# Graph layer kernel: the kernel row's scale from its norm, squared and summed by ScalarE, beside VectorE's next language product

## The chip, the cores and the metric

The kernel runs on 1 core of one Trainium2 chip. The metric is the device time of one execution in microseconds (us), the median of the runs shown.

## The reference

Two layers act on x (8 sequences, 1024 rows, 512 wide). The first, a recurrence over the 1024 rows, is not touched by the change. The second, for each sequence of the batch, is this:

```python
h = jnp.maximum(_layernorm(x), 0.0)
z_l, z_g, v = h @ W_lang.T, h @ W_grav.T, h @ W_V.T
zn = z_l / jnp.maximum(norm(z_l), EPS)
A_l = jnp.maximum(zn @ zn.T, 0.0) * not_eye
d2 = jnp.maximum(sq + sq.T - 2.0 * (z_g @ z_g.T), 0.0)
A_g = jnp.exp(-d2 / (2.0 * sigma * sigma)) * not_eye
K_l = _row_stochastic_causal(A_l, adj)      # times adj, rows divided by their sums
K_g = _row_stochastic_causal(A_g, adj)
K = w_l * K_l + (1.0 - w_l) * K_g
out = x + (K @ v) @ W_O.T
```

K is 1024 x 1024 for each of the 8 sequences, and is made in 8 row blocks of 128 rows.

## The kernel before

The program has three parts one after the other: the weights' preparation, the recurrence (`step`, until about 5250 us) and the graph layer, which the change touches. The graph layer is a loop over b, the 8 sequences, which the prediction calls batches. TensorE (PE), ScalarE (ACT), VectorE (DVE) and SyncE (SP) each have their own instruction list, written by hand; semaphores tie them. W_O is folded into W_V ahead of the loop. Every product is made of three float16 products (high and low parts, `PART_PAIRS`), so each operand is split: ScalarE writes the high part, VectorE the low one.

In each batch TensorE first makes z_g, z_l, v and the transposes of z. Then it goes through the 8 row blocks i (0 to 7), and this is the place of the change. Its order for block i is:

- `sims(1, i+1)`: gravity products of the next block, then i+1 transposes of earlier blocks (L1209)
- in block 0 only, `sims(0, 1)`: language products of block 1
- `transpose(i)`: 8 transposes of the scaled K (L1217), which wait for `K_ready`
- `sims(0, i+2)`: language products of the block after next; they wait for `above_copied`, since they write the two banks that ScalarE's `keep_above` reads
- `apply(i)`: K times v, 24 matmuls (L1106, operands KT and v), which wait for `KT_done`

VectorE's order for block i is:

- `grav_add(i)` (L1017, L1020), which waits for `sim_g`, then `lang_coef(i)` (L1010 to L1012)
- `transposed(i-1)`: the low part of the transposed K, KT_lo (L1057), which releases `apply(i-1)`
- `grav_adj(i)` (L1027 to L1034)
- `kernel_rows(i)`: K = SUM_G * A_g + A_l (L1040), its largest absolute value (L1043), the scale and its reciprocal (L1045, L1047), K times the reciprocal (L1048, `K_ready`), the scale for the output (L1049)
- `lang(i+1)`: the language product of the next block (L1004), which reads TensorE's `sims(0, i+1)` and writes the same A_l; it sets `l_used`
- `out_rows(i-1)` for i of 1 and more (L1066), which waits until TensorE has done `apply(i-1)`
- work on the next batch's rows: statistics in blocks 0 and 1 (L930), `row_means` in block 2, `normal_row` in block 3 (L944)

ScalarE's order for block i is: KT_hi of block i-1 (L828), exp of the gravity row (L839), A_l times its coefficient (L841, `l_scaled`), and `keep_above(i+1)` (L832), which waits for `l_used` of lang(i+1).

Of the kernel before, what the change touches and what calls it, by code (L numbers as in the profile page):

```python
# [8 lines left out]
BF16 = mybir.dt.bfloat16  # L9
# [4 lines left out]
P = 128  # L14
# [15 lines left out]
START, DMA_START = 1, 16  # L30
EXP_MASK = 0x7F800000
RSQRT_SEED = float(0x5F3759DF)


def rsqrt_pieces(dve, link, settle, x, y, t):
# [25 lines left out]
def build(nc, x, adj, b1, W2, b2, W_lang, W_grav, W_V, W_O, gate_logit, log_sigma, out):  # L61
    ctx = ExitStack()
    with ctx:
        x1 = nc.dram_tensor("x1", (B, T, D), F32, kind="Internal").ap()

        def sb(stack, name, shape, dt=F32):
            return stack.enter_context(nc.sbuf_tensor(name, shape, dt))

        def sem(name):
            return ctx.enter_context(nc.semaphore(name))  # L70
# [583 lines left out]
        with ExitStack() as tmp:  # L654
# [19 lines left out]
            coef = sb(tmp, "coef", [P, 4])  # L674
            SUM_L, SUM_G, SUM_BELOW = coef[:, 0:1], coef[:, 1:2], coef[:, 2:3]
            biggest = sb(tmp, "biggest", [P, 2])
            out_scale = sb(tmp, "out_scale", [P, 2])
            gate = sb(tmp, "gate", [P, 8])
            WL, WG, INV_SIGMA2 = gate[:, 2:3], gate[:, 3:4], gate[:, 4:5]
# [21 lines left out]
            sim_l, sim_g, l_used, g_used = sem("sim_l"), sem("sim_g"), sem("l_used"), sem("g_used")  # L701
            above_copied, g_added, exp_done = sem("above_copied"), sem("g_added"), sem("exp_done")
            coef_l, l_scaled = sem("coef_l"), sem("l_scaled")
            K_ready, KT_ps, KT_hi, KT_done = sem("K_ready"), sem("KT_ps"), sem("KT_hi"), sem("KT_done")
            o_ps, o_done, out_scaled = sem("o_ps"), sem("o_done"), sem("out_scaled")
            vlink, adjm_in, adjm_done = sem("vlink"), sem("adjm_in"), sem("adjm_done")
# [2 lines left out]
            Z_DOWN = 1.0 / D  # L709
            SIM_SCALE = float(1 << 14)  # L710
            K_TOP = float(1 << 14)
            SMALLEST = 1e-34

            two_banks = [psum[:, 2 * z:2 * z + 2, :].rearrange("p a c -> p (a c)") for z in range(2)]
            gauss = rows_g[:, :, :].rearrange("p n d -> p (n d)")
# [68 lines left out]
            @block.scalar  # L784
            def _(act):
                act.wait_ge(g_in, 32)

                nc.scalar.activation(gate[:, 2:3], gate[:, 0:1], ACT.Exp, scale=-1.0).then_inc(gexp, 1)
                nc.scalar.activation(gate[:, 4:5], gate[:, 1:2], ACT.Exp).then_inc(gexp, 1)
                def hT_first(n, i):  # L790
                    act.wait_ge(hT_ps, n * 8 + i + 1)
                    nc.scalar.activation(hT[0][:, i % 4, (i // 4) * 512:(i // 4) * 512 + 512], bank[i % 4][:, :],
                                         ACT.Relu).then_inc(hT_hi, 1)

                for i in range(8):
                    hT_first(0, i)
                with act.Fori(0, B) as b:
                    for n in range(2 * NT):

                        act.wait_ge(z_ps, b * (2 * NT) + n + 1)  # L800
                        z, r = (1, n) if n < NT else (0, n - NT)
                        ps = bank[z_bank(n)]
                        nc.scalar.activation((rows_l, rows_g)[z][:, r, :], ps[:, :], ACT.Copy,
                                             scale=Z_DOWN).then_inc(z_copied, 1)
                        nc.scalar.activation(ps[:, :], ps[:, :], ACT.Square, scale=Z_DOWN,
                                             accum_out=ss[:, z, r:r + 1]).then_inc(z_squared, 1)

                    def v_first(i):
                        act.wait_ge(v_ps, b * NT + i + 1)
                        nc.scalar.activation(v[0][:, i, :], bank[v_bank(i)][:, :], ACT.Copy,  # L810
                                             scale=Z_DOWN).then_inc(v_hi, 1)

                    def zT_first(n):
                        act.wait_ge(zT_ps, b * 16 + n + 1)
                        z = 1 if n < 8 else 0
                        nc.scalar.activation(zT[z][0][:, n % 4, (n % 8 // 4) * 512:(n % 8 // 4) * 512 + 512],
                                             bank[zt_bank(n)][:, :], ACT.Copy).then_inc(zT_hi, 1)

                    for i in range(NT):
                        v_first(i)  # L820
                        zT_first(2 * i)
                        zT_first(2 * i + 1)

                    def transposed(i):

                        for q in range(2):
                            act.wait_ge(KT_ps, b * (2 * NT) + 2 * i + q + 1)
                            nc.scalar.activation(KT[0][:, q * 512:q * 512 + 512], bank[4 + q], ACT.Copy).then_inc(KT_hi, 1)  # L828

                    def keep_above(j):  # L830
                        act.wait_ge(l_used, b * NT + (j + 1 + START))
                        nc.scalar.activation(above_row(j), two_banks[0][:, (j + 1) * P:], ACT.Copy).then_inc(above_copied, 1)  # L832

                    keep_above(0)
                    for i in range(NT):
                        if i:
                            transposed(i - 1)
                        act.wait_ge(g_added, b * NT + i + 1)
                        nc.scalar.activation(gauss_row(i), gauss_row(i), ACT.Exp, scale=EXP_SCALE).then_inc(exp_done, 1)  # L839
                        act.wait_ge(coef_l, b * NT + i + 1)  # L840
                        nc.scalar.activation(A[0][:, :], A[0][:, :], ACT.Copy, scale=SUM_L).then_inc(l_scaled, 1)  # L841
                        if i + 1 < NT - 1:
                            keep_above(i + 1)
                    for i in range(4):
                        hT_first(b + 1, i)
                    transposed(NT - 1)
                    for i in range(4, 8):
                        hT_first(b + 1, i)

            @block.vector  # L850
            def _(dve):
# [20 lines left out]
                                                 ALU.mult, ALU.add))  # L872
                    link(nc.vector.tensor_scalar(isc[:, which].bitcast(I32), e, float(-(14 << 23)), None, ALU.add))

                for semaphore in (K_ready, KT_done, o_done, l_used):
                    dve.sem_inc(semaphore, START)
                for semaphore in o_out:
                    dve.sem_inc(semaphore, DMA_START)
# [84 lines left out]
                with dve.Fori(0, B) as b:  # L963
# [72 lines left out]
                    def kernel_rows(i):  # L1036

                        dve.wait_ge(KT_done, b * (2 * NT) + (2 * i + START))
                        dve.wait_ge(l_scaled, b * NT + i + 1)
                        link(nc.vector.scalar_tensor_tensor(K[:, :], A[1][:, :], SUM_G, A[0][:, :],  # L1040
                                                            ALU.mult, ALU.add))

                        link(nc.vector.tensor_reduce(biggest[:, 0:1], K[:, :], AX.X, ALU.max,  # L1043
                                                     apply_absolute_value=True))
                        link(nc.vector.tensor_scalar(biggest[:, 0:1], biggest[:, 0:1], 1.0 / K_TOP, SMALLEST,  # L1045
                                                     ALU.mult, ALU.max))
                        link(nc.vector.reciprocal(biggest[:, 1:2], biggest[:, 0:1]))  # L1047
                        nc.vector.tensor_scalar(K[:, :], K[:, :], biggest[:, 1:2], None, ALU.mult).then_inc(K_ready, 1)  # L1048
                        nc.vector.tensor_tensor(out_scale[:, i % 2:i % 2 + 1], biggest[:, 0:1], OUT_INV,  # L1049
                                                ALU.mult).then_inc(out_scaled, 1)  # L1050
# [7 lines left out]
                                                    ALU.subtract).then_inc(KT_done, 1)  # L1058

                    def out_rows(i):  # L1060
                        dve.wait_ge(out_scaled, b * NT + i + 1)
                        dve.wait_ge(xr_in[i % 2], (b * (NT // 2) + i // 2 + 1) * 16)

                        dve.wait_ge(o_out[i % 2], (b * (NT // 2) + i // 2) * 16 + DMA_START)
                        dve.wait_ge(o_ps, b * NT + i + 1)
                        nc.vector.scalar_tensor_tensor(o[:, i % 2, :], bank[6 + i % 2][:, :],  # L1066
                                                       out_scale[:, i % 2:i % 2 + 1], xr[:, i % 2, :],
                                                       ALU.mult, ALU.add).then_inc(o_done, 1)

                    for i in range(NT):  # L1070
                        grav_add(i)
                        if i == 0:
                            lang(0)
                        lang_coef(i)
                        if i:
                            transposed(i - 1)
                        grav_adj(i)
                        kernel_rows(i)
                        if i + 1 < NT:
                            lang(i + 1)  # L1080
                            if i:
                                out_rows(i - 1)
                        if i < 2:
                            for j in range(4 * i, 4 * i + 4):
                                row_stats(b + 1, j)
                        elif i == 2:
                            row_means()
                        elif i == 3:
                            for j in range(NT):
                                normal_row(j)  # L1090
# [182 lines left out]
```

## Time and profile before

| | us |
|---|---|
| median of 3 runs | 6850.31 (6847.86 to 6861.11) |
| the profiled execution, its own time | 6852.74 |
| its span | 6850.1 |
| PE busy | 6256.5 (91%) |
| DVE busy | 4767.3 (70%) |
| ACT busy | 2640.5 (39%) |

The recurrence takes the first three quarters. The graph layer's eight batches begin, by TensorE's first `sims` of each, at 5404.80, 5592.02, 5779.05, 5970.06, 6161.12, 6352.30, 6543.16 and 6731.93 us: 187 us apart at first, 191 later. Busy shares over the whole span say little on a stage of 8 blocks in which three engines wait for one another; there it is read from the timeline which wait ends last.

### The profile page before, as it was taken

To read this page: it belongs to the slowest core of one execution; us is meant where nothing else is said; L and a number is where in the kernel's file an instruction comes from. 1 tells how busy PE (TensorE), PEld (TensorE's weight loads), DVE (VectorE), ACT (ScalarE), POOL (GpSimd) and SP (SyncE) were. 2 spreads that over 40 slices of the span, in tenths; PEclk is the share of its full clock that TensorE was granted. 3 is DMA by queue.
4 is the path that set the end of the run, shared out by engine and by line. 5 is a ranking of instruction groups with operands and counts; after the bars stand their busy time and mean duration, and the time that the engine had idled before them with its cause. 6 is when DMAs were issued, how large, how long until landed. Compare 5 with 4: busy or idle time off the path is not lost. (4 is left out here: it accounts for less than half of the span.)

```text
span 6850.1 us, 352617 instructions
## 1 busy us (share of the span) xinstructions
PE 6256.5 (91%) x146088; PEld 5027.3 (73%) x146088; DVE 4767.3 (70%) x26672; ACT 2640.5 (39%) x11293; POOL 240.4 (4%) x1035
## 2 busy tenths in 40 slices
PE   5999999999999999999999999999997899999999
PEld 4888888888888888888888888888885455555555
DVE  6777777777777777777777777777775666566666
ACT  1444444444444444444444444444442333333333
POOL 0000000000000000000000000000000000000000
PEclk6555555555555555555555555555555999999999
DMA  1000000000000000000000000000002011101111
GB/s 63 4 22 4 22 4 22 4 22 4 22 22 4 22 4 22 4 22 4 22 4 22 4 22 4 22 22 4 22 4 73 22 35 35 35 29 35 38 38 35
DMA packets 64639, 141.33 MB, mean 21 GB/s; under 512 B 7360, under 2 KB 7360, under 8 KB 63168
## 3 DMA queue, kind: packets, MB, share of 16 engines
q1 hardware_dynamic: 63168, 119.57, 5.6%
q8 instruction: 1185, 19.42, 1.2%
q14 instruction: 286, 2.34, 0.1%
HBM read 85.99 MB, written 33.55 MB: 17 GB/s over the span
## 5 line engine op out<-in xcount | busy, mean ns | idle before, releaser
L559 PEld LDWEIGHTS psum<-mem,w1m_hi 128*128 128x128 f16 x32768 | 1838.2, 104 | 508.1 <-DVE mem L398 453.1
L559 PEld LDWEIGHTS psum<-hid,w2t_hi 128*128 128x128 f16 x32768 | 1853.0, 104 | 425.1 <-DVE hid L501 409.1
L559 PE MATMUL psum<-mem,w1m_hi 128*128 128x24 bf16 x32768 | 1938.4, 182 | 238.5 <-DVE mem L398 186.0
L559 PE MATMUL psum<-hid,w2t_hi 128*128 128x24 bf16 x32768 | 1986.9, 182 | 149.3 <-DVE hid L501 53.7
L559 PE MATMUL psum<-hid,w2t_lo 128*128 128x24 bf16 x32768 | 1966.2, 181 | 2.7 <-issue 2.6
L559 PE MATMUL psum<-mem,w1m_lo 128*128 128x24 bf16 x32768 | 1917.7, 181 | 0.0
L559 PEld LDWEIGHTS psum<-hid,w2t_lo 128*128 128x128 f16 x32768 | 1877.0, 105 | 3.3 <-issue 3.0
L559 PEld LDWEIGHTS psum<-mem,w1m_lo 128*128 128x128 f16 x32768 | 1850.2, 105 | 0.0
L338 ACT ACTIVATE hid<-pre_sum 128x16 f32<-128x16 f32 x4096 | 794.8, 216 | 1097.4 <-DVE pre_sum L494 1065.3
L494 DVE TENSOR_REDUCE pre_sum<-psum 128x16 f32<-128x64 f32 x4096 | 804.8, 222 | 421.3 <-PE psum L559 397.9
L501 DVE TENSOR_TENSOR hid<-hid 128x16 f32<-128x16 f32 x8192 | 951.1, 170 | 2.1
L367 DVE TENSOR_REDUCE prod<-psum 128x16 f32<-128x64 f32 x2048 | 453.1, 221 | 714.6 <-PE psum L559 714.4
L355 ACT ACTIVATE factors<-prod 128x16 f32<-128x16 f32 x2048 | 458.8, 224 | 1167.0 <-DVE prod L367 1039.3
L358 ACT ACTIVATE mem<-new 128x16 f32<-128x16 f32 x2048 | 457.5, 223 | 664.5 <-DVE new L374 664.5
L578 PE MATMUL psum<-tok_hi,w1t_lo 128*128 128x128 f16 x2056 | 644.2, 313 | 0.0
L578 PE MATMUL psum<-tok_lo,w1t_hi 128*128 128x128 f16 x2056 | 644.2, 313 | 0.0
L374 DVE TENSOR_TENSOR_SCAN new<-factors,addends 128x48 f32<-128x48 f32 x2048 | 527.8, 258 | 130.1
L578 PE MATMUL psum<-tok_hi,w1t_hi 128*128 128x128 f16 x2056 | 549.3, 267 | 1.0 <-DVE pre L484 1.0
L381 DVE TENSOR_TENSOR addends<-prod,new 128x32 f32<-128x32 f32 x2048 | 394.4, 193 | 35.1
L392 DVE TENSOR_TENSOR mem<-new 128x16 f32<-128x16 f32 x2048 | 369.3, 180 | 71.1
L301 POOL COPY hist<-new 128x32 f32 x1024 | 238.1, 233 | 4971.5 <-DVE addends L530 4971.5
L398 DVE TENSOR_TENSOR mem<-mem 128x16 f32<-128x16 f32 x2048 | 350.4, 171 | 35.4
(210 smaller groups left out, 6999.1 us busy)
## 6 DMA issues: line engine op xcount, KB each, us to landing
xa<-in_x SPq DMA_DIRECT2D x72, 256.0 KB, 4.6
rows_l<-x SPq DMA_DIRECT2D x9, 2048.0 KB, 8.8
xc<-in_x SPq DMA_DIRECT2D x64, 256.0 KB, 4.2
x<-xo SPq DMA_DIRECT2D x64, 256.0 KB, 3.5
xr<-x SPq DMA_DIRECT2D x64, 256.0 KB, 2.7
out<-o SPq DMA_DIRECT2D x64, 256.0 KB, 2.1
adj_sb<-in_adj SPq DMA_DIRECT2D x1, 4096.0 KB, 13.3
adj_m<-in_adj SPq DMA_DIRECT2D x1, 4096.0 KB, 21.0
```

Source lines behind the costliest of these rows:

```text
L338: nc.scalar.activation(hid[:, GT * g:GT * g + GT, 0, :], pre_sum[:, GT * g:GT * g + GT, :], ACT.Gelu, scale=inv_s12).then_inc(gelu_ready[g ...
L355: nc.scalar.activation(factors[:, 2 * h:2 * h + 2, :, 1], prod[:, 2 * h:2 * h + 2, :], ACT.Tanh, scale=half_inv_s2).then_inc(operands_read ...
L358: nc.scalar.activation(mem[:, 2 * h:2 * h + 2, 0, :], new[:, 2 * h:2 * h + 2, :, NEW], ACT.Copy).then_inc(mem_ready[h], 1)
L367: nc.vector.tensor_reduce(prod[:, 2 * h:2 * h + 2, :], p_ps[h].rearrange("p m s b -> p m b s"), AX.X, ALU.add).then_inc(psum_read[h], 1)
L374: nc.vector.tensor_tensor_scan(flat(new, k), flat(factors, k), flat(addends, k), 0.0, ALU.mult, ALU.add).then_inc(mem_new[h], 1)
L381: nc.vector.tensor_tensor(addends[:, k, :, 0:2], prod[:, k, :].unsqueeze(3).to_broadcast([P, 2, B, 2]), new[:, k, :, NEW].unsqueeze(3).to_ ...
L392: nc.vector.tensor_tensor(mem[:, k, 1, :], new[:, k, :, NEW], new_hi[:, k, :], ALU.subtract).then_inc(mem_r1[h], 1)
L398: nc.vector.tensor_tensor(mem[:, k, 2, :], mem[:, k, 1, :], mem_hi[:, k, 1, :], ALU.subtract).then_inc(mem_ready[h], 1)
L494: nc.vector.tensor_reduce(pre_sum[:, GT * g:GT * g + GT, :], y_ps[g].rearrange("p m s b -> p m b s"), AX.X, ALU.add).then_inc(ysum_ready[g ...
L501: nc.vector.tensor_tensor(hid[:, k, i + 1, :], hid[:, k, i, :], hid_hi[:, k, i, :], ALU.subtract).then_inc((hid_r1, hid_ready)[i][g], 1)
L559: last = nc.tensor.matmul(banks[m // per][:, at:at + W], w[i][:, k, m * P:(m + 1) * P], parts[:, k, :, :], start=first and m % per == 0 an ...
L578: last = nc.tensor.matmul(bank[6 + half][:, at:at + FW // 2], w1t[w][:, k, m * P:(m + 1) * P], tok[x][:, k, half * FW + at:half * FW + at ...
```

## The change

The largest absolute value of a row of K is no longer taken. VectorE makes K and signals `K_raw`; ScalarE squares K (the squares go to a bfloat16 tile that nobody reads) and sums along the row into `biggest[:, 0:1]`; meanwhile VectorE does `lang(i+1)`; then VectorE takes a rough square root of the sum with two integer-style operations, and goes on as before: scale, reciprocal, K times it, output scale. The divisor of a row is thus its approximate norm and no longer its largest element; the output scale undoes either. In block 7 there is no `lang`.

```diff
+SQRT_SEED = float(0x1FBD1DF5)
...
+            squares = sb(tmp, "squares", [P, T], BF16)
...
-            SMALLEST = 1e-34
+            SMALLEST = 1e-18
...
                         nc.scalar.activation(A[0][:, :], A[0][:, :], ACT.Copy, scale=SUM_L).then_inc(l_scaled, 1)
+                        act.wait_ge(K_raw, b * NT + i + 1)
+                        nc.scalar.activation(squares[:, :], K[:, :], ACT.Square,
+                                             accum_out=biggest[:, 0:1]).then_inc(K_squared, 1)
                         if i + 1 < NT - 1:
                             keep_above(i + 1)
...
-                        link(nc.vector.scalar_tensor_tensor(K[:, :], A[1][:, :], SUM_G, A[0][:, :],
-                                                            ALU.mult, ALU.add))
-
-                        link(nc.vector.tensor_reduce(biggest[:, 0:1], K[:, :], AX.X, ALU.max,
-                                                     apply_absolute_value=True))
+                        dve.wait_ge(out_scaled, b * NT + (i + START))
+                        nc.vector.scalar_tensor_tensor(K[:, :], A[1][:, :], SUM_G, A[0][:, :],
+                                                       ALU.mult, ALU.add).then_inc(K_raw, 1)
+
+                    def row_scale(i):
+
+                        dve.wait_ge(K_squared, b * NT + i + 1)
+                        norm = biggest[:, 0:1].bitcast(I32)
+                        link(nc.vector.tensor_single_scalar(norm, norm, 1, ALU.logical_shift_right))
+                        link(nc.vector.tensor_scalar(norm, norm, 1.0, SQRT_SEED, ALU.mult, ALU.add))
                         link(nc.vector.tensor_scalar(biggest[:, 0:1], biggest[:, 0:1], 1.0 / K_TOP, SMALLEST,
                                                      ALU.mult, ALU.max))
...
                         if i + 1 < NT:
+                            dve.wait_ge(K_raw, b * NT + i + 1)
                             lang(i + 1)
-                            if i:
-                                out_rows(i - 1)
+                        row_scale(i)
+                        if i and i + 1 < NT:
+                            out_rows(i - 1)
```

The order of VectorE in block 0, before. `biggest` is the row's largest value, `K` the kernel row, `A_l` what `lang` writes; a row that is not there holds a register instruction.

```order
L1040 SCALAR_TENSOR_TENSOR K<-A_g,coef,A_l 128x1024 [waits l_scaled,KT_done,vlink]
L1043 TENSOR_REDUCE biggest<-K 128x1 [waits vlink]
L1045 TENSOR_SCALAR biggest<-biggest 128x1 [waits vlink]
L1047 RECIPROCAL biggest<-biggest 128x1 [waits vlink]
L1048 TENSOR_SCALAR K<-K,biggest 128x1024 [waits vlink]
L1049 TENSOR_TENSOR out_scale<-biggest,g_consts 128x1
L1004 SCALAR_TENSOR_TENSOR A_l,coef<-psum,adj_m 128x1024 [waits sim_l]
```

The same place in the changed kernel, whose line numbers are a few higher:

```order
L1047 SCALAR_TENSOR_TENSOR K<-A_g,coef,A_l 128x1024 [waits l_scaled,out_scaled,KT_done,vlink]
L1010 SCALAR_TENSOR_TENSOR A_l,coef<-psum,adj_m 128x1024 [waits sim_l,K_raw]
L1054 TENSOR_SCALAR biggest<-biggest 128x1 [waits K_squared]
L1055 TENSOR_SCALAR biggest<-biggest 128x1 [waits vlink]
L1056 TENSOR_SCALAR biggest<-biggest 128x1 [waits vlink]
L1058 RECIPROCAL biggest<-biggest 128x1 [waits vlink]
L1059 TENSOR_SCALAR K<-K,biggest 128x1024 [waits vlink]
L1060 TENSOR_TENSOR out_scale<-biggest,g_consts 128x1
```

The reduction is gone, two one-column operations have come, and the language product (L1004, now L1010), with its wait for TensorE (`sim_l`), stands ahead of everything that makes `K_ready`.

ScalarE from block 0 on, before (L832 is `keep_above`, L828 the high part of the transposed K):

```order
L839 ACTIVATE rows_g<-rows_g,g_consts 128x1024 [waits g_added]
L841 ACTIVATE A_l<-A_l,coef 128x1024 [waits coef_l]
L832 ACTIVATE above_l<-psum 128x768 [waits l_used]
L828 ACTIVATE KT_hi<-psum 128x512 [waits KT_ps] x2
L839 ACTIVATE rows_g<-rows_g,g_consts 128x896 [waits g_added]
```

and in the changed kernel:

```order
L842 ACTIVATE rows_g<-rows_g,g_consts 128x1024 [waits g_added]
L844 ACTIVATE A_l<-A_l,coef 128x1024 [waits coef_l]
L846 ACTIVATE squares,biggest<-K 128x1024 [waits K_raw]
L835 ACTIVATE above_l<-psum 128x768 [waits l_used]
L831 ACTIVATE KT_hi<-psum 128x512 [waits KT_ps] x2
```

The squaring stands between the scaling of A_l and `keep_above`. TensorE's list is the same in both kernels but for line numbers.

## Rows read from the trace of the kernel before

**Rows 1.** The page: busy time of the engines, and TensorE's granted clock in 40 slices

```profile
PE 6256.5 (91%) x146088; PEld 5027.3 (73%) x146088; DVE 4767.3 (70%) x26672; ACT 2640.5 (39%) x11293; POOL 240.4 (4%) x1035
...
PEclk6555555555555555555555555555555999999999
```

**Rows 2.** Waits from 5380 us on: engine, line, waited for; total us, times, longest

```profile
PE psum L1106 <- DVE KT_lo L1057: 57.2, 56, 2.3
...
DVE rows_g L1017 <- PE psum L1209: 13.6, 16, 1.6
...
PE psum L1106 <- ACT above_l L832: 10.4, 8, 1.3
```

**Rows 3.** Groups by line, graph layer: busy us, mean ns; idle before

```profile
L1043 DVE TENSOR_REDUCE biggest<-K 128x1 f32<-128x1024 f32 x64 | 78.1, 1220 | 2.2
...
L841 ACT ACTIVATE A_l<-A_l,coef 128x1024 f32<-128x1024 f32 x64 | 73.3, 1145 | 5.3 <-DVE coef L1012 4.5
...
L805 ACT ACTIVATION_READ_ACCUMULATOR psum<-psum 128x1 f32 x128 | 24.0, 188 | 0.0
```

**Rows 4.** Timeline, batch 1, block 0: start us, us, instruction, [idle before]

```profile
5607.59 1.28 DVE L1040 SCALAR_TENSOR_TENSOR K<-A_g,coef,A_l 128x1024 f32<-128x1024 f32 x1
...
5610.17 0.15 DVE L1045 TENSOR_SCALAR biggest<-biggest 128x1 f32<-128x1 f32 x1
5610.35 0.16 DVE L1047 RECIPROCAL biggest<-biggest 128x1 f32<-128x1 f32 x1
5610.55 0.75 DVE L1048 TENSOR_SCALAR K<-K,biggest 128x1024 f32<-128x1024 f32 x1
...
5611.40 0.27 PE L1209 MATMUL psum<-ident,above_l 128*128 128x128 f32 x1
5611.51 1.04 PE L1217 MATMUL psum<-ident,K 128*128 128x128 f32 x8
5611.71 1.23 DVE L1004 SCALAR_TENSOR_TENSOR A_l<-psum,adj_m 128x1024 f32<-128x1024 f32 x1 [0.34 <-PE psum L1209]
...
5612.86 2.47 DVE L930 BATCH_NORM_STATS2 g_stats<-rows_l 128x6 f32<-128x512 f32 x4
5612.98 0.81 ACT L832 ACTIVATE above_l<-psum 128x768 f32<-128x768 f32 x1 [6.31 <-DVE A_l L1004]
...
5613.85 0.28 PE L1106 MATMUL psum<-zT_l_hi 128*128 128x256 f16 x1 [1.30 <-ACT above_l L832]
...
5618.36 0.39 PE L1106 MATMUL psum<-v_hi,KT_hi 128*128 128x512 f16 x1 [0.22 <-DVE KT_lo L1057]
```

**Rows 5.** Timeline, batch 1, block 2: end of apply(1), out_rows(1), the next grav_add, apply(2)

```profile
5637.10 0.38 PE L1106 MATMUL psum<-v_hi,KT_lo 128*128 128x512 f16 x1
...
5638.19 0.75 DVE L1066 SCALAR_TENSOR_TENSOR o<-psum,out_scale,xr 128x512 f32<-128x512 f32 x1
...
5642.64 0.88 DVE L1017 SCALAR_TENSOR_TENSOR rows_g<-psum,ss,half_sq 128x640 f32<-128x640 f32 x1
...
5645.77 0.39 PE L1106 MATMUL psum<-v_hi,KT_hi 128*128 128x512 f16 x1 [0.81 <-DVE KT_lo L1057]
```

**Rows 6.** Timeline, batch 1: apply(3), the grav_add behind block 4, apply(6)

```profile
5659.70 0.39 PE L1106 MATMUL psum<-v_hi,KT_hi 128*128 128x512 f16 x1 [2.18 <-DVE KT_lo L1057]
...
5667.59 0.62 DVE L1017 SCALAR_TENSOR_TENSOR rows_g<-psum,ss,half_sq 128x384 f32<-128x384 f32 x1 [0.78 <-PE psum L1209]
...
5691.17 0.39 PE L1106 MATMUL psum<-v_hi,KT_hi 128*128 128x512 f16 x1 [2.29 <-DVE KT_lo L1057]
```

**Rows 7.** The chain: apply(3), apply(6) of batch 1, the same of batch 2

```profile
5659.70 7.30 PE psum L1106 x36
...
5691.17 5.35 PE psum L1106 x24
...
5846.73 8.96 PE psum L1106 x36
...
5879.85 7.04 PE psum L1106 x24
```

More of the change, by code:

```diff
@@ L703, in build @@
             coef_l, l_scaled = sem("coef_l"), sem("l_scaled")
+            K_raw, K_squared = sem("K_raw"), sem("K_squared")
             K_ready, KT_ps, KT_hi, KT_done = sem("K_ready"), sem("KT_ps"), sem("KT_hi"), sem("KT_done")
@@ L873, in powers @@
                     link(nc.vector.tensor_scalar(isc[:, which].bitcast(I32), e, float(-(14 << 23)), None, ALU.add))
-                for semaphore in (K_ready, KT_done, o_done, l_used):
+                for semaphore in (K_ready, KT_done, o_done, l_used, out_scaled):
                     dve.sem_inc(semaphore, START)
@@ L1060, in out_rows @@
                     def out_rows(i):
-                        dve.wait_ge(out_scaled, b * NT + i + 1)
+                        dve.wait_ge(out_scaled, b * NT + (i + 1 + START))
                         dve.wait_ge(xr_in[i % 2], (b * (NT // 2) + i // 2 + 1) * 16)
```

## The prediction

> **What bounds the kernel.** I read the page first [rows 1]. Most of the span is the recurrence, where TensorE is granted its 1.2 GHz level (digit 5); the change does not touch it. In the graph layer TensorE has 2.4 GHz nearly throughout (digit 9) and is busy nearly all the time; so what counts is where TensorE waits. The table of waits [rows 2] gives two places in the row blocks: apply waits for KT_lo from VectorE, 57.2 us in 56 waits, 7.15 a batch; and sims(0, 2) waits for ScalarE's copy above_l, 1.3 in each batch. Together 8.4 us a batch is all that faster vector work can win, 68 us.
>
> The timeline says which of these waits VectorE's length sets. In batch 1, apply(i) waited 0.22, 0, 0.81, 2.18, 0.33, 0.86, 2.29 and 0.47 us for i of 0 to 7 [rows 4 to 6]. In blocks 2 and 3 VectorE has the next batch's layer norm to do as well and comes late by itself: L1017 starts with no idle time before it [rows 5]. Behind block 4 L1017 sat idle 0.78 for TensorE's transposes L1209 [rows 6], and such waits are 13.6 us in 16 [rows 2]. There the way is round in a circle: TensorE's sims, VectorE's grav_add and KT_lo, TensorE's apply. Nothing that shortens VectorE's work between K and grav_add shortens it.
>
> **The parts of the change.** *The reduction* (1220 ns [rows 3], 1.26 with the gap to the next start [rows 4]) leaves VectorE; two one-column operations come, at 0.2 each (L1045 to L1047 is 0.18 start to start, L1047 to L1048 0.20 [rows 4]). That frees 0.86 us a block, if ScalarE is in time.
>
> *Is it in time?* ScalarE's square over 1024 columns has no row. The nearest is L841, 1145 ns over the same columns, and the read of the sum after it 188 ns [rows 3], together 1.33, less some overlap; as a lower end, L841 scales by a pointer and the square does not, so I allow down to 1.2. The Trainium skill, "ScalarE: Activation LUTs", What ACT_TABLE_LOAD costs, gives 186 ns and 0.833 ns a column without a pointer operand; an estimate from that page is 1.04 us ahead of the read. VectorE meanwhile does lang, which lets the next instruction start after 1.15 (5611.71 to 5612.86 [rows 4]). So VectorE waits 0 to 0.2 us; I take 0.15, and 0.7 us freed a block. K_ready comes later after K than now: 0.04 + 1.15 + 0.15 + 0.8 + 0.75 = 2.9 instead of 2.43 (5608.87 to 5611.30 [rows 4]). From block 1 on this is covered by TensorE's products, since no wait of L1217 for K stands in the table of waits; if those products were gone, each block would show it. The squaring holds keep_above back by some tenths, while lang comes over 2 us sooner: nothing. The wait for out_scaled of the block before is met long before. The tables are no matter: Square and Exp alternate in the loop already.
>
> *Block 0* is the exception. There TensorE makes sims(0, 1) only after sims(1, 1), right ahead of transpose(0), and lang(1) cannot start before 5611.71, while K was done at 5607.59 + 1.28 = 5608.87 [rows 4]. Before, VectorE used this time for the reduction and the scaling, and K_ready came at 5611.30, just under TensorE's need at 5611.51. Now the scaling stands behind lang(1): 5612.86 + 4 x 0.2 + 0.75 = 5614.4. TensorE stands idle from 5611.67 to 5614.45, 2.8 us. Its 8 transposes take 0.87 to the next start, so sims(0, 2) starts at 5615.3 instead of 5613.85 (its own wait of 1.30 for above_l is gone: the copy ends at 5613.79 [rows 4]). VectorE's statistics L930 start at 5614.4 instead of 5612.86, and with them grav_add(1) and KT_lo(0) are 1.55 later. KT_lo released apply(0) before, and does again: **+1.55 us a batch.**
>
> *Block 1* lets VectorE catch up to TensorE: L1017 started about 0.6 behind TensorE's products; that goes and 0.1 of idle time comes.
>
> *Block 2*: counted in the shifted time, K is ready 0.57 sooner. But out_rows(1) needs apply(1), whose last matmul ends at 5637.10 + 0.38 = 5637.48 [rows 5]; with about 0.1 for the signal L1066 starts at 5637.6 instead of 5638.19, and everything to apply(2) follows: **-0.59 us a batch**, out of a wait of 0.81.
>
> *Block 3*: L1066 is free of apply(2), the 0.7 comes through: **-0.70**, and the wait of apply(3) goes from 2.18 to 1.48 [rows 6].
>
> *Blocks 4 to 7*: nothing, by the circle above. In block 7 there is no lang, K_ready comes 0.5 later, under TensorE's transposes for the next batch, which stand ahead of transpose(7).
>
> Sum without the clock: (1.55 - 0.59 - 0.70) x 8 = **+2.1 us**.
>
> *The clock.* The 36 matmuls behind the wait of 2.18 take 7.30 us in batch 1 and 8.96 in batch 2, the 24 behind the wait of 2.29 take 5.35 and 7.04 [rows 7]: TensorE fell to 1.2 GHz right behind these waits. It did so in 5 of 8 batches at apply(3) and 4 of 8 at apply(6), and never behind the shorter waits (0.8 to 1.3, three a batch). One drop costs 1.66 to 1.69, all nine 15.1 us. The change makes the first wait shorter (1.48, nearer to the waits that never did it: I take no drop), leaves the second (4), and adds one of 2.8 in block 0. That is longer than both, so at least 9 in 16, at most all: I take 7 of 8. Eleven drops instead of nine: **+3.3 us**. All later work hangs on TensorE by then, so a drop in block 0 is paid nearly whole.
>
> Total +5.4. The profiled execution took 6852.74, so 6858.1; the median of the runs is 2.4 lower, so for the median I say **6856**.
>
> **The rivals.**
>
> *A, slower: the new wait in block 0 costs the clock every time.* Eight drops there, and the 1.48 at apply(3) keeps its five: 2.1 + 13.4 = 15.5 us more, 6866, over the bound of 0.2%. For it: 2.8 us is the longest wait of the stage, and which batches show drops changes over the span without a change in the waits. Against: three of eight batches had neither. It decides from about seven net drops more. 0.11.
>
> *B, the clock spares it.* No drop in block 0 or at apply(3): 2.1 - 5 x 1.67 = -6.2, 6844. The Trainium skill, "TensorE: Matmul & The Clock Gate", Loop structure matters more than you think, names waiting for a DMA as what makes the clock fall, and VectorE's copying out of PSUM as what does not; by that rule the new wait costs nothing in clock and B it is. The trace disagrees for waits on VectorE of 2.2 us. 0.15.
>
> *C, ScalarE comes late.* If the sum came 2.0 us or more after K, the freed 0.86 would be gone, and with it blocks 2 and 3: 12.4 + 3.3 = 15.7, also 6866. Against: 1.33 by rows 3, and ScalarE has nothing else to do then. 0.05.
>
> *D, faster: VectorE's 0.7 reaches all waits.* Then apply(2) to apply(6) give 0.7, 0.7, 0.33, 0.7 and 0.7, 3.1 a batch, less the 1.55: -12.6, and the nine drops shrink as well, down to 6830. Against: L1017's idle time [rows 6]. 0.04.
>
> The change could also fail to do what it says, by loads of tables for Square; nothing in the lists shows one. 0.02, slower. The forecast has 0.63.
>
> **The numbers.** About 0.2%, 13.7 us, is what a measurement of this kernel can tell from no change: 6836.6 to 6864.0. The forecast and B lie inside; A, C at their prices just outside, D outside below. Low end: B, with two drops fewer at apply(6) besides, 6841. High end: A's 6866 and one for the spread, 6867. Faster 0.05, same 0.80, slower 0.15.
>
> **What would show it.** In the changed profile: L1043 gone, a square of about 1.1 us and a read of 0.19 on ScalarE; transposes of K in block 0 idle about 2.8 us for VectorE, in every batch; sims(0, 2) no longer waiting for above_l; apply(2) waiting about 0.2, apply(3) about 1.5, apply(4) to apply(7) as before; L1066 in block 2 waiting for TensorE; L1054 waiting 0 to 0.2 for ScalarE. Batches without a drop 187.4 us apart. I am wrong if lang(1) is not held up by sims(0, 1), if the waits of apply(4) to apply(6) shrink, or if the drops number under 5 or over 15.

## The result, and the profile after

The changed kernel took 6867.38 us (median of 12 runs, 6860.66 to 6871.78), the kernel before 6851.26 in the same series (12 runs, 6841.88 to 6862.68): a ratio of 1.0022, 95% interval 1.0014 to 1.0030, so 16 us slower. That is above the 6856 that was forecast and 0.4 us over the upper end of the range, 6867. The ratio is just over the 0.2% that the forecast took for no change, and its interval reaches to both sides of it.

The page of the profile, which answers to [rows 1]: VectorE's busy time is down by 51 us and ScalarE's up by 73, as meant.

```profile
PE 6266.0 (91%) x146088; PEld 5036.8 (73%) x146088; DVE 4716.1 (69%) x26736; ACT 2713.7 (40%) x11421; POOL 237.9 (3%) x1035
```

The waits from 5380 us on, to be held against [rows 2]:

```profile
PE psum L1119 <- DVE KT_lo L1068: 47.6, 48, 2.3
DVE rows_g L1023 <- PE psum L1222: 33.4, 32, 1.5
...
DVE o L1077 <- PE psum L1119: 29.6, 24, 2.5
...
DVE A_l L1010 <- PE psum L1222: 22.7, 8, 2.8
PE psum L1230 <- DVE K L1059: 22.6, 8, 2.8
...
DVE biggest L1054 <- ACT squares L846: 9.7, 8, 1.2
```

TensorE's wait for KT_lo is down from 57.2 to 47.6 us, its wait for above_l (10.4) is gone, and in their place stands one that was not there: L1230, the transposes of K, for VectorE's scaling, 22.6 us, 2.8 in each batch. By waits alone TensorE stood still about as long as before (70.2 against 67.6 us). VectorE, faster now, waits more for TensorE: L1023 33.4 us instead of 13.6, and L1010, the language product of block 1, 22.7 us. Of ScalarE it waits only in block 7, where there is no lang: 8 times 1.2 us, and TensorE is busy with something else then.

The groups by line show what the squaring costs ScalarE (busy us, mean ns):

```profile
L846 ACT ACTIVATE squares<-K 128x1024 bf16<-128x1024 f32 x64 | 67.6, 1057 | 185.1 <-DVE K L1047 185.1
...
L846 ACT ACTIVATION_READ_ACCUMULATOR squares<-K 128x1 f32 x64 | 11.9, 186 | 0.0
```

1057 ns and 186. From the end of K to the end of the sum it is 1.2 us (5615.54 to 5616.74 in the rows below), the lower of the two bounds that were set. The Trainium skill ("ScalarE: Activation LUTs", What ACT_TABLE_LOAD costs) gives 186 ns and 0.833 ns a column for such an instruction, an estimate of 1.04 us; this trace agrees to 0.02.

Block 0 of batch 1 in the timeline, the counterpart of [rows 4] (start us, us, instruction, idle before):

```profile
5614.26 1.28 DVE L1047 SCALAR_TENSOR_TENSOR K<-A_g,coef,A_l 128x1024 f32<-128x1024 f32 x1
...
5616.55 0.19 ACT L846 ACTIVATION_READ_ACCUMULATOR squares<-K 128x1 f32 x1
...
5618.02 0.27 PE L1222 MATMUL psum<-ident,above_l 128*128 128x128 f32 x1
...
5618.40 1.23 DVE L1010 SCALAR_TENSOR_TENSOR A_l<-psum,adj_m 128x1024 f32<-128x1024 f32 x1 [2.85 <-PE psum L1222]
...
5620.31 0.75 DVE L1059 TENSOR_SCALAR K<-K,biggest 128x1024 f32<-128x1024 f32 x1
...
5621.11 1.97 PE L1230 MATMUL psum<-ident,K 128*128 128x128 f32 x8 [2.83 <-DVE K L1059]
```

K is done at 5615.54. ScalarE has its sum at 5616.7. VectorE, however, stands ahead of lang(1) until TensorE's sims(0, 1) end at 5618.3, and only then scales K, for which TensorE has been waiting since that same moment: each waits for the other's last piece, in turn. And the 8 transposes then take 1.97 us where they took 1.04.

That is the clock. Two windows of batch 1, one right behind the wait in block 0, one behind the wait of apply(6) (columns: length, then PE, PEld, DVE, ACT, POOL busy, granted clock, DMA):

```profile
5621.50:5623.50 2.00, 2.00 (x11) 1.77 (x10) 2.00 (x5) 0.98 (x2) 0.00 (x0) 0.50 0.00 0
5700.00:5702.00 2.00, 2.00 (x6) 0.63 (x5) 1.76 (x4) 0.02 (x1) 0.00 (x0) 0.50 0.00 0
```

A granted clock of 0.50 is the 1.2 GHz level. Such a stretch at half clock behind a wait is called a drop here. The chain of the same batch, as in [rows 7]: sims(0, 2), which took 3.9 us in the kernel before (5613.85 to 5617.76), then apply(3), then apply(6):

```profile
5623.08 4.53 PE psum L1119 x24
...
5668.00 7.30 PE psum L1119 x36
...
5699.47 6.95 PE psum L1119 x24
```

The 36 matmuls at apply(3) have full speed in all 8 batches (five were at 8.96 to 8.99 before). The 24 behind the wait of apply(6) take 6.9 to 7.0 in all 8, and block 0 has its drop in all 8: 16 drops instead of 9. Batches are 190.9 to 191.3 us apart, where the kernel before had 187.0 and 187.2 in the two without a drop.

About 2.9 us of the 16.8 between the two profiled spans lie ahead of the graph layer (its first batch begins at 5407.74 instead of 5404.80), in the recurrence, whose code is the same. The first batch began between 5398.35 and 5410.15 in the traces of this study. So below, parts are compared by batches, and totals by medians.

### The profile page after: what moved, and what is told of

Same layout as the page of the kernel before. It is cut to its first block and busy times, and to the rows that moved or that the text cites. A ratio compares the mean times of both kernels' runs of the same rounds, so it can differ in the third digit from the quotient of the medians.

```text
span 6866.9 us, 352930 instructions
## 1 busy us (share of the span) xinstructions
PE 6266.0 (91%) x146088; PEld 5036.8 (73%) x146088; DVE 4716.1 (69%) x26736; ACT 2713.7 (40%) x11421; POOL 237.9 (3%) x1035
```

## The experiments

The theory: the change gains at apply(2) and apply(3) what VectorE is spared; it loses more in block 0, where lang(1) has to wait for TensorE and K_ready behind it; and the clock's drops behind the waits double the loss. Rival 1: ScalarE's way from K to K_ready is the loss, in every block. Rival 2: only the waits count, and the clock costs the same either way. The line numbers differ a little from kernel to kernel.

**Block 0's order undone alone**

```diff
+                        if i == 0:
+                            row_scale(i)
                         if i + 1 < NT:
                             dve.wait_ge(K_raw, b * NT + i + 1)
                             lang(i + 1)
-                        row_scale(i)
+                        if i:
+                            row_scale(i)
```

> The changed kernel, but in block 0 alone row_scale(0) stands ahead of lang(1), so that K_ready(0) does not wait for sims(0, 1). Theory (the loss is block 0's order, and the clock drop behind its wait): TensorE's wait of 2.82 us at transpose(0) shrinks to about 0.3, no drop to 1.2 GHz in block 0, apply(0) starts 26.5 us after the batch's first sims instead of 29.0; apply(2) and apply(3) keep their gains (waits 0.2 and 1.8); the only drops left are those behind the 2.3 us wait of apply(6), 4 to 8 of them. Time 8 to 15 us under the kernel before, 6836 to 6844. Rival 1 (the longer way from K over ScalarE to K_ready costs in every block): no gain over the changed kernel, about 6865. Rival 2 (only the wait matters, drops come anyway in some other place): 8 x 2.5 less minus nothing, 6847 or more, with as many drops as before.

Measured: 6840.63 us, ratio to the kernel before 0.9985 (0.9976 to 0.9994), 27 us under the changed kernel's 6867.38 (25 by the two ratios). Waits of its trace:

```profile
PE psum L1122 <- DVE KT_lo L1068: 49.4, 56, 2.3
...
DVE biggest L1054 <- ACT squares L846: 19.4, 16, 1.2
...
PE psum L1122 <- ACT above_l L835: 8.7, 8, 1.1
...
PEld psum L1233 <- DVE K L1059: 3.2, 8, 0.4
```

The wait for K is down to 0.4 us on the weight loads (PEld), VectorE waits 1.2 us for ScalarE in block 0 as well, and apply(0) starts 26.4 us behind the batch's first sims. Four drops are left, in batches 2, 4, 6 and 7, all behind the wait of apply(6). This order was worth 25 to 27 us, more than the whole loss. Rival 1 falls: ScalarE's way from K is as long as in the changed kernel, in block 0 too. Of the 12 us under the kernel before, though, a part is the clock, with four drops instead of nine.

**The order alone, without ScalarE**

```diff
                         if i + 1 < NT:
                             lang(i + 1)
-                            if i:
-                                out_rows(i - 1)
+                        row_scale(i)
+                        if i and i + 1 < NT:
+                            out_rows(i - 1)
```

on the kernel before, with `row_scale` the reduction of the largest value and all that follows it.

> The kernel before (largest value taken by VectorE), with lang(i+1) moved ahead of the reduction in every block, and nothing given to ScalarE. Theory: TensorE waits about 3.6 us at transpose(0), as K_ready(0) comes at the end of lang(1) plus 2.4; VectorE saves nothing, so apply(2) and apply(3) wait 0.8 and 2.2 as before; a drop in block 0 in all 8 batches and at least the nine of before: 8 x 2.4 + 8 x 1.2 = 29 us slower than before or more (up to 43), 6880 to 6894. Rival 1 (ScalarE's path is the loss): within 5 us of before.

Measured: 6888.98 us, ratio 1.0050 (1.0037 to 1.0064), 36 us slower. Its wait for K, over all batches and in block 0 of batch 1 from the timeline:

```profile
PE psum L1220 <- DVE K L1050: 29.6, 8, 3.7
...
5624.53 0.69 PE L1220 MATMUL psum<-ident,K 128*128 128x128 f32 x2 [3.70 <-DVE K L1050]
```

The wait comes 8 times, once in each batch, though lang stands ahead of the reduction in every block. So its place in block 0 does the harm whoever takes the scale. The trace has 19 drops: 8 in block 0, 6 at apply(3) and 5 at apply(6). One step of the expectation missed: apply(2) waited 0.24, not 0.8. A likely reason is that VectorE's lag behind TensorE is covered where TensorE itself loses time in block 0; no run tests that.

**The sum by ScalarE, without the cover of lang**

```diff
+                        row_scale(i)
                         if i + 1 < NT:
                             dve.wait_ge(K_raw, b * NT + i + 1)
                             lang(i + 1)
-                        row_scale(i)
```

> The changed kernel with row_scale(i) ahead of lang(i+1) in every block: ScalarE squares and sums, but VectorE stands still meanwhile. Theory (the cover by lang is what makes the hand-over pay from block 1 on, and is wrong in block 0 alone): VectorE is 0.4 us a block longer than before instead of 0.7 shorter, so apply(2) waits 1.2 and apply(3) 2.6; block 0 as in the experiment on its order (no wait of 2.8). Without the clock 8 x 0.9 = 7 us over before; with a drop behind apply(3) in most batches up to 8 us more: 6856 to 6870. Rival (only block 0 matters): as the experiment on block 0's order, 6841.

Measured: 6867.72 us, ratio 1.0029 (1.0017 to 1.0041). VectorE's wait for ScalarE and TensorE's for KT_lo in its trace:

```profile
DVE biggest L1054 <- ACT squares L846: 77.8, 64, 1.2
PE psum L1119 <- DVE KT_lo L1068: 70.0, 56, 2.9
```

Every one of 64 blocks now waits 1.2 us for the sum; in batch 1 apply(2) waited 1.26 and apply(3) 2.90 (2.6 was expected), and apply(3) has its drops again in 4 of the 8 batches. Not expected was that apply(6) waits 2.7 instead of 2.3 us; it has 7 drops. From block 1 on, then, lang ahead of the scaling is right, and the hand-over pays only with it. It is wrong in block 0 alone.

**Keeping TensorE busy.** The remaining kernels put products of 512 columns into TensorE's waits, ahead of the wait for VectorE. They write the bank that the next apply overwrites, and nobody reads them; that is work which the reference does not have. At apply(3) and apply(6) they start once VectorE has taken the output of two blocks before out of that bank. Kernels with such products in all their long waits are called busy below.

```diff
+                    def warm(i):
+                        for k in range(WARM.get(i, 0)):
+                            nc.tensor.matmul(bank[6 + i % 2][:, :], zT[1][0][:, k % KD, 0:P], zT[1][0][:, k % KD, 0:512],
+                                             start=True, stop=True)
```

In the changed kernel, `WARM = {0: 12}`:

> The changed kernel, with 12 products of 512 columns into bank 6, which nobody reads, ahead of transpose(0), so that TensorE works through 2.6 of its 2.8 us of wait. Theory (half of block 0's loss is the clock): K_ready(0) comes when it did, but there is no drop in block 0; apply(0) starts 27.9 us after the first sims instead of 29.0; 8 x 1.1 = 9 us under the changed kernel, 6858. Rival 2 (the clock costs nothing here, the wait is all): as the changed kernel, 6867. A third way: the extra products delay the transposes and it is slower than 6867.

Measured: 6849.42 us, ratio to before 0.9997 (0.9987 to 1.0006), 18 us under the changed kernel with no useful work moved. Its batch 1: the 8 transposes of K in block 0 from the timeline, then apply(6) from the chain:

```profile
5614.22 1.09 PE L1239 MATMUL psum<-ident,K 128*128 128x128 f32 x8 [0.23 <-DVE K L1059]
...
5691.46 5.35 PE psum L1119 x24
```

The transposes take 1.09 us where they took 1.97. There is no drop in block 0 in any batch, and apply(0) starts 27.9 us behind the first sims, as expected. The other half of the 18 us was not expected (6858 was): only 4 batches have a drop behind apply(6), where the changed kernel has 8. That wait is 2.3 us in both.

In the kernel before, `WARM = {3: 9, 6: 9}`:

> The kernel before, with 9 products of 512 columns (1.9 us, into the output bank that apply overwrites) ahead of the wait of apply(3) and of apply(6), which waited 2.2 and 2.3 us. Theory: none of the drops of before (nine in its profile, 1.66 us each) is left, all batches are 187 us apart, 15 us under before, 6836. Rival 2: no change from before, 6851. A third way: drops come in other places all the same, batches of 189 to 191 us remain.

Measured: 6837.56 us, ratio 0.9977 (0.9968 to 0.9987), 15.0 us less, and no drop is left. Nine drops of 1.67 us are 15.1, but so close an agreement is luck: the interval of the ratio goes from 9 to 22 us, and the same kernel measured again, below, gives 10.3. All its batches are 187.4 to 187.8 us apart. Rival 2 falls.

In the changed kernel, `WARM = {6: 9}`:

> The changed kernel with such products in the wait of apply(6) alone (9). Theory: 8 drops behind apply(6) go, 8 x 1.6 = 13 us under the changed kernel, 6854, and the 8 drops of block 0 stay (apply(0) at 29.0 behind the first sims). Rival (the two drops hang on one another, so that those of block 0 go as well when the batches become shorter): 6845.

Measured: 6846.45 us, ratio 0.9999 (0.9990 to 1.0009). Here the rival was nearer. The transposes of K in block 0, in batches 0 and 4:

```profile
5425.08 1.09 PE L1239 MATMUL psum<-ident,K 128*128 128x128 f32 x8 [2.82 <-DVE K L1059]
...
6179.13 1.97 PE L1239 MATMUL psum<-ident,K 128*128 128x128 f32 x8 [2.82 <-DVE K L1059]
```

Three batches had no drop in block 0 and five had one, behind the same wait of 2.8 us. Taking the drops at one place changes their number at the other.

In the changed kernel, `WARM = {0: 12, 6: 9}`, the change without clock effects:

> The changed kernel with such products in the waits of block 0 (12) and of apply(6) (9). Theory: the change without any clock effect. It should stand over the kernel before made busy (6837.6) by what the waits say alone: apply(0) 1.5 later, apply(2) 0.6 and apply(3) 0.4 to 0.7 sooner, 8 x 0.3 to 0.5 = 2 to 4 us: 6840 to 6842. Rival (the change costs more than these waits show): 6846 or more.

Measured: 6840.56 us, ratio 0.9991 (0.9982 to 1.0000), with no drop, as expected. Its waits of apply(2) and apply(3) in batch 1:

```profile
5643.04 0.39 PE L1119 MATMUL psum<-v_hi,KT_hi 128*128 128x512 f16 x1 [0.23 <-DVE KT_lo L1068]
...
5656.55 0.39 PE L1119 MATMUL psum<-v_hi,KT_hi 128*128 128x512 f16 x1 [1.75 <-DVE KT_lo L1068]
```

**The version that beats both kernels**: block 0's order mended, and `WARM = {3: 6, 6: 9}`:

> The kernel with block 0's order mended, plus products that nobody reads in the waits of apply(3) (6 of them) and apply(6) (9), so that no drop should be left. Theory: that kernel had 4 drops at apply(6), 1.65 us each: 6840.6 - 6.6 = 6834; against the kernel before made busy in the same way (6837.6), 8 x 0.9 = 7 less: 6830. So 6829 to 6835, faster than both kernels. Rival (drops come back elsewhere): 6840.

Measured: 6831.22 us, ratio 0.9978 (0.9968 to 0.9987): 16 us under the kernel before in the same series, 36 under the changed one. Its chain in batch 1 has apply(0) with the sims behind it, and apply(3) at full speed behind a wait of 0.46:

```profile
5611.29 9.25 PE psum L1122 x48
...
5651.63 7.30 PE psum L1122 x36
```

**The same once more, side by side.** The kernel before differs by some us from one series of runs to another, and the differences among the busy kernels are no larger. So four went on one chip together.

> The kernel before with products in the waits of apply(3) and apply(6), again, so as to stand on one chip beside the next three. Theory: 6837 as the first time, no drops.

> The changed kernel with products in the waits of block 0 and apply(6), again, on the same chip. Theory: 3 to 5 us over the kernel before made busy, as the batches' starts in the first traces stand 0.45 us further apart and apply(3) comes 0.57 later in each: 6840 to 6842. Rival (the change costs more apart from the clock, as the ratios to the kernel before of the two earlier calls, 0.9977 and 0.9991, would have it): 9 us or more over it.

> Block 0's order mended and busy, again, on the same chip. Theory: 6 to 9 us under the kernel before made busy (apply(3) comes 0.93 sooner in each of 8 batches): 6829 to 6832. Rival: no gain over it, since ratios to the kernel before were 0.9977 and 0.9978.

> The changed kernel as it is, on the same chip. Theory: 22 to 27 us over its busy version (8 drops in block 0 at 1.1, 8 behind apply(6) at 1.6), 6864 to 6868, with the same 16 drops in its trace. Rival (the count of drops is chance, and the first trace an outlier): fewer than 13 drops, and a median nearer to 6858.

| kernel | median us | to before, busy | ratio to the kernel before |
|---|---|---|---|
| before | 6850.26 | +10.3 | |
| before, busy | 6839.94 | | 0.9986 (0.9977 to 0.9995) |
| changed, busy | 6843.84 | +3.9 | 0.9992 (0.9983 to 1.0001) |
| block 0's order mended, busy | 6832.63 | -7.3 | 0.9976 (0.9966 to 0.9985) |
| changed | 6868.14 | +28.2 | 1.0022 (1.0013 to 1.0032) |

The change without the clock costs 3.9 us. The clock takes 24.3 us of the changed kernel and 10.3 of the kernel before, so of the 17.9 us between the two, 14.0 are the clock's. The changed kernel's trace had 15 drops this time, 8 in block 0 and 7 behind apply(6). With block 0's order mended, the same change is worth 7.3 us, all of it without the clock. The kernel before, busy, came 2.4 us higher than in its first series, which shows how far a few microseconds between series can be trusted.

The 31 runs of the kernel before spread over 18 us here (6843.65 to 6862.01), the 11 of its busy version over 4 (6839.05 to 6843.04). So its nine drops are the count of one execution, and the count probably differs from one to the next; only one trace of it is on record.

## Why the forecast came out low

*Right.* VectorE's part, by the timeline: lang(1) held up by sims(0, 1); K_ready(0) late; TensorE idle 2.83 us in block 0 in every batch (forecast 2.8); the wait for above_l gone; apply(0) 1.57 later in the version with block 0 kept busy (forecast 1.55: it started 27.91 behind the first sims there and 26.34 in batch 1 before). apply(2) waited 0.23 (forecast about 0.2) behind an L1066, now L1077, that waits 0.68 for TensorE. apply(4) to apply(7) waited 0.33, 0.86, 2.29 and 0.47, to the hundredth as before: the circle among sims, KT_lo and apply held, and rival D with it fell. Rival C fell: ScalarE was in time from block 0 to 6. One link was right only without the drop: KT_lo was to release apply(0) again. It does where block 0 is kept busy (a wait of 0.22); in the changed kernel apply(0) waits for nobody, as TensorE, held back by the drop, is itself the last to come.

*The small misses.* The term of block 3, -0.70, measured -0.42: apply(3) waited 1.76, not 1.48. VectorE stood idle 0.47 us there ahead of K, in each of the 8 batches, with its own instruction in front of it and no other engine behind the wait:

```profile
5656.56 1.28 DVE L1047 SCALAR_TENSOR_TENSOR K<-A_g,coef,A_l 128x1024 f32<-128x1024 f32 x1 [0.47 <-DVE coef L1040]
```

The sum without the clock was +2.1; with 1.57 - 0.58 - 0.42 = 0.57 a batch it is 4.6 by the timeline, and 3.9 by the medians side by side. ScalarE's sum was there almost at once (L1054 started 0.03 after lang let it), where 0.15 had been allowed. In the changed kernel's trace, 2.4 us more than before lie between the start of apply(7) and the first sims of the next batch, over 7 batches, where the forecast had nothing; part of it is scatter, as that stretch differs by 0.5 to 1.7 us between two traces of one kernel as well.

*The step that failed* is the clock's term, +3.3 us; side by side it measured +14.0. In its count, eleven drops were forecast, 7 in block 0 and 4 behind apply(6), against nine; there were 8 and 8 in one trace, 8 and 7 in the other. Sixteen is also over the 15 that the forecast itself had named as a sign of being wrong. Block 0 came as forecast, if at 1.0 to 1.2 us each instead of 1.67 (apply(0) at 28.9 to 29.1 instead of 27.9), and no drop at apply(3) was right. What failed is "leaves the second (4)": the wait of apply(6) was left as it was, and its drops doubled. Two errors partly cancel here: sixteen drops at the forecast's price would be 11.7 us over nine; by the starts and durations in the two traces they are 22.1 us (9.2 in block 0, 12.9 at apply(6)) against 15.1, 7.0 more. The other 7.0 of the 14.0 are 4.8 that the kernel before loses less by its medians (10.3) than by its one trace, and 2.2 that the changed kernel loses more (24.3). Rival A had the right size, 6866, by another mixture: it kept the five at apply(3) and had none more at apply(6).

Why they doubled is not settled. Behind the same wait of 2.3 us there were 4 drops in 8 batches before, 8 and 7 in the changed kernel, 4 with block 0 busy, and 4 with block 0's order mended. In block 0 the 2.8 us brought 8, and 5 where apply(6) was kept busy. So it depends on more than the wait in front. With block 0's order mended, the wait of apply(6) and all of TensorE's waits ahead of it in the row blocks are the same to 0.02 us in every batch, and batches 2, 4, 6 and 7 have the drop while the others do not. What differs there is the moment at which the wait falls. That this moment decides, and that the change moved it, is likely, but no run here tested it by itself, and it stays open.

*The rule that was weighed.* The Trainium skill, "TensorE: Matmul & The Clock Gate", Loop structure matters more than you think, has a wait for a DMA take the clock away, and VectorE's copying not; in its loop the next matmuls follow at once. Here TensorE stood still for VectorE, and keeping it busy in those waits brought 15.0 and 10.3 us before the change and 24.3 after it. So the rule does not carry over to a wait for VectorE: the measurement decides. The section What's actually happening says that the clock goes by how busy the engine has been of late; with that the six traces of busy kernels agree, which have no drop.

## What to carry to other kernels

When work is moved to another engine under the cover of a third piece of work, look at that piece's own inputs in the first and the last round of the loop, where the order is often another: here the cover waited for TensorE in block 0, and leaving that block's order as it was turned 16 us lost into 12 gained. An engine that becomes free earlier helps only at the waits it is itself the last to end; the idle time in front of it in the trace tells which these are. And when a wait of TensorE is lengthened or added, count what follows it at half clock, at all waits of the loop and not only at the new one; the number of drops in the old trace is no measure of what they will be in the new. Products that nobody reads, put into the waits of both kernels and measured side by side, tell how much of a loss is the clock.

## What the runs showed of the hardware

- TensorE fell from 2.4 to 1.2 GHz behind waits of 2.2 to 3.7 us, not every time, and in the row blocks of these traces never behind waits up to 1.8 us. One drop cost mostly 0.9 to 1.7 us; the longest, behind the wait of 2.90 at apply(3) without the cover of lang, cost 3.0 (the 24 matmuls took 8.31 us instead of 5.35, in batch 1).
- The number of drops behind one wait can shift by several when another wait is filled, some 75 us away in the loop: 8 behind apply(6) became 4 when block 0 was kept busy.
- VectorE has short idle times (0.30 us ahead of the reciprocal, L1047, in block 1 before; 0.47 ahead of K, L1047, in block 3 after) that no other engine explains, and that moved with the change.
